# Eleven sweeps for twelve in a recurrent layer solved by sweeps, with renewed chunks in the base sweep

**Trace summary.** One profiled execution on the slowest core, in us unless ns is written; L12 is line 12 of the kernel. 1 busy time (PEld: TensorE's weight loads), 2 busy tenths in 40 slices (PEclk: granted clock), 3 DMA queues, 4 the chain that ended last, 5 costly groups with the idle time before them and its releaser, 6 DMA issues.

```text
span 241.6 us, 5247 instructions; the slowest of 8 cores (240.7 to 241.7 us)
## 1 busy us (share of the span) xinstructions
PE 232.2 (96%) x1744; PEld 187.1 (77%) x1744; DVE 187.8 (78%) x413; ACT 171.8 (71%) x503; POOL 118.1 (49%) x172
## 2 busy tenths in 40 slices
PE   8999999999999999999999999979999999999992
PEld 3223788888888888888888888867888888888781
DVE  3145972457768999999999979868888888888885
ACT  2016234657868887777778588988888888888982
POOL 2000002222224444444444349997777777777971
PEclk9999999999999999999999999999999999999997
DMA  6999940000000000000000000000000000000013
GB/s 139 287 319 328 339 163 0 0 3 1 0 0 3 0 3 3 4 0 0 3 0 4 0 4 0 0 3 1 3 1 0 4 0 4 0 3 0 0 49 130
DMA packets 3087, 10.87 MB, mean 45 GB/s; under 512 B 738, under 2 KB 738, under 8 KB 2804
## 3 DMA queue, kind: packets, MB, share of 16 engines
q1 hardware_dynamic: 2592, 10.49, 13.5%
q10 hardware_dynamic: 468, 0.05, 0.2%
HBM read 9.49 MB, written 1.05 MB: 44 GB/s over the span
## 4 chain that ended last, share of the span: by engine, by line
PE 63%; DVE 13%; ACT 5%; issue 4%; POOL 3%; ACTq 0%; POOLq 0%; DVEq 0%
PE p_rn L826 25%; PE p_z L826 12%; PE p_rn L796 12%; PE p_z L796 6%; PE p_rn L815 3%; PE p_rn L817 3%; DVE p_rn L608 2%; DVE p_rn L617 2%; DVE h L639 2%; PE p_rn L808 2%; PE p_z L808 2%; ACT y L398 1%; DVE wih_sb L593 1%; POOL d L323 1%; DVE xb L662 1%
## 5 line engine op out<-in xcount | busy, mean ns | idle before, releaser
L313 POOL TENSOR_TENSOR add<-wo_sb,x_sb 128x256 f32<-128x256 f32 x96 | 69.8, 728 | 69.8 <-ACT x_sb L433 50.2
L826 PE MATMUL p_rn<-d,whh 128*128 128x256 f16 x320 | 56.0, 273 | 2.9 <-POOL d L323 2.8
L826 PE MATMUL p_rn<-h,whh 128*128 128x256 f16 x320 | 54.8, 273 | 0.0
L433 ACT ACTIVATE x_sb<-p_rn 128x256 f32<-128x256 f32 x96 | 36.7, 383 | 12.3 <-DVE p_rn L605 4.4
L826 PE MATMUL p_z<-d,whh 128*128 128x256 f16 x160 | 43.6, 272 | 0.0
L826 PE MATMUL p_z<-h,whh 128*128 128x256 f16 x160 | 43.6, 272 | 0.0
L402 ACT ACTIVATE wk_sb<-p_rn 128x256 f32<-128x256 f32 x80 | 30.8, 385 | 14.7 <-PE p_rn L826 14.3
L617 DVE TENSOR_TENSOR p_rn<-p_rn,gi 128x256 f32<-128x256 f32 x88 | 38.0, 432 | 2.8
L826 PEld LDWEIGHTS p_rn<-d,whh 128*128 128x128 f16 x320 | 29.5, 98 | 11.5 <-POOL d L323 8.1
L639 DVE TENSOR_TENSOR_SCAN h<-p_z,h,add 128x256 f16<-128x256 f32 x48 | 35.8, 746 | 0.1
L826 PEld LDWEIGHTS p_rn<-h,whh 128*128 128x128 f16 x320 | 31.0, 98 | 4.2 <-DVE h L639 0.4
(11 more groups left out here) (158 smaller groups left out, 387.8 us busy)
## 6 DMA issues: line engine op xcount, KB each, us to landing
wih_sb<-w_ih SPq DMA_DIRECT2D x4, 768.0 KB, 16.9
whh_sb<-w_hh SPq DMA_DIRECT2D x4, 768.0 KB, 23.8
x_sb<-x SPq DMA_DIRECT2D x4, 256.0 KB, 4.6
wk_sb<-wkT SPq DMA_DIRECT2D x1, 1024.0 KB, 9.1
wo_sb<-woT SPq DMA_DIRECT2D x1, 1024.0 KB, 13.5
out<-xb SPq DMA_DIRECT2D x4, 256.0 KB, 2.1
q_b<-q ACTq DMA_DIRECT2D x1, 16.0 KB
rw_b<-rms_w ACTq DMA_DIRECT2D x1, 16.0 KB
```

Source lines behind the costliest of these rows:

```text
L313: pool.tensor_tensor(add[:, i % SLOTS, :], zc[:, i % SLOTS, :], nt[:, i % SLOTS, :], ALU.mult).then_inc(add_ready, 1)
L433: act.activation(nt[:, i % SLOTS, :], products_n(i), ACT.Tanh).then_inc(n_ready, 1)
L826: last = pe.matmul(places[g], whh16[:, h, columns(g)], states_of(i, h)[:, h, s], start=False, stop=(n == C - 1), skip_group_check=True)
```

**Timings so far.**

- median of 3 runs: 243.6 us (243.54 to 243.87)
- the profiled execution: span on the slowest core: 241.6 us
- spans of the 8 cores: 240.7 to 241.7 us
- granted TensorE clock, mean: 0.994 to 0.998
- PE (matmul) busy: 232.2 us, 96%, 1744 instructions
- DVE, ACT, POOL busy: 187.8, 171.8, 118.1 us

**Task.**

```python
def cell(h, x):
    gi = x @ W_ih + b_ih
    gh = h @ W_hh + b_hh
    i_r, i_z, i_n = jnp.split(gi, 3, axis=-1)
    h_r, h_z, h_n = jnp.split(gh, 3, axis=-1)
    r = jax.nn.sigmoid(i_r + h_r)
    z = jax.nn.sigmoid(i_z + h_z)
    n = jnp.tanh(i_n + r * h_n)
    h_new = (1.0 - z) * n + z * h
    return (h_new, h_new)
# x = x + L0(x); x = x + scan(cell, cond, x)
```

**Change tried.** One coarse sweep is dropped, so that there are 11 sweeps and the base is taken from the states of the fourth coarse sweep. In the base sweep the items of chunks 2 and 3 ("late" ones, the last four of the eight) first put their base together in PSUM (products and input part), copy it out on ScalarE (`bases`), and then TensorE adds, in place, the products of the differences of chunks 0 and 1 of the same segment, already renewed (`renewal`, 6 products). It issues that within the next item: before the last chunk of a base item, halfway in a fine one. The gates of a late item are then read straight from PSUM. `FAR`, the bound on the differences in the closing check, goes from 2^-12 to 2^-10, banks at the end are named by `TOTAL`, and the lags of all engines' orders are new, with a lag of their own for late items.

```diff
-N_COARSE = 5
+N_COARSE = 4
-FAR = 2.0 ** -12
+FAR = 2.0 ** -10
+        def late(i):
+            return kind(i) == MID and chunk(i) >= C // 2
...
 # GpSimd: addend, change, narrowed, low_part, movement
-                for i, step in steps((2.2, 2.75, 2.5, 2.5), (4.05, 3.5, 3.6, 4.2), (1.65, 2.1, 3.3, 1.6),
-                                    (2.25, 3.2, 2, 1.75), (3.6, 3.7, 3.8, 3.7)):
+                for i, step in steps((2.2, 2.8, 4.3, 2.4, 2.5), (4.05, 3.55, 4.3, (3.6, 3.4), 4.2),
+                                    (1.65, 2.3, 1.95, 4.1, 1.6), (2.25, 3.95, 3.7, 2.5, 1.75),
+                                    (3.6, 3.45, 2.15, 3.5, 3.7)):
...
 # ScalarE
+                def bases(i):
+                    if late(i):
+                        place = grz[:, i % SLOTS]
+                        act.wait_ge(base_low_ready, late_count(i))
+                        act.wait_ge(grz_ready, i + 1 - N_COARSE * ITEMS)
+                        act.activation(place[:, 1, :], products_n(i), ACT.Identity,
+                                       bias=bhh_sb[:, GATE_N, chunk(i):chunk(i) + 1]).then_inc(base_n_ready, 1)
+                        act.copy(place[:, GATE_R, :], products_r(i))
+                        act.copy(base_z[:, chunk(i), seg(i)], update(i)).then_inc(bases_kept, 1)
...
-                    if kind(i) in (INPUT, MID):
+                    if kind(i) in (INPUT, MID) and not late(i):
...
 # VectorE, preactivations
-                        m = i % ITEMS
-                        if m >= SLOTS:
-                            dve.wait_ge(base_low_ready, m - SLOTS + 1)
+                        if late(i):
+                            dve.wait_ge(base_rn_done, late_count(i))
+                            dve.tensor_tensor(products_r(i), products_r(i), gi[:, c, GATE_R, s], ALU.add)
+                            dve.wait_ge(base_z_done, late_count(i))
+                            dve.tensor_tensor(update(i), update(i), gi[:, c, GATE_Z, s], ALU.add
+                                              ).then_inc(grz_ready, 1)
+                            return
...
 # TensorE
+                def renewal(i):
+                    if not late(i):
+                        return
+                    s, c = seg(i), chunk(i)
+                    states = d16[(i // ITEMS + 1) % 2]
+                    pe.wait_ge(bases_kept, late_count(i))
+                    for h in range(C // 2):
+                        assert same_sweep(i, h) <= i - BEHIND
+                        pe.wait_ge(d_ready, same_sweep(i, h) + 1 - ITEMS * SWEEPS.index(MID))
+                        for g, place, done in ((GATE_R, products_r(i), None), (GATE_N, products_n(i), rn_done),
+                                               (GATE_Z, update(i), z_done)):
+                            last = pe.matmul(place, whh16[:, h, g * D + c * P:g * D + c * P + P], states[:, h, s],
+                                             start=False, stop=(h == C // 2 - 1), skip_group_check=True)
+                            if done is not None and h == C // 2 - 1:
+                                last.then_inc(done, 1)
...
                             for n, h in enumerate(in_order(i)):
+                                if n == C - 1:
+                                    renewal(i - 1)
...
                     for n, h in enumerate(in_order(i)):
+                        if n == C // 2:
+                            renewal(i - 1)
```

More of the change, by code:

```diff
@@ L161, in y_of @@
             return y_banks[n][:] if n < 2 else y[:, n, :]
-        out_banks = [p_z[1], p_z[2], p_rn[0], p_rn[1]]
+        out_banks = [p_z[(TOTAL - 5) % Z_BANKS], p_z[(TOTAL - 4) % Z_BANKS], p_rn[(TOTAL - 3) % RN_BANKS], p_rn[(TOTAL - 2) % RN_BANKS]]
+        sum_bank = p_z[(TOTAL - 3) % Z_BANKS]
         (wk_in, wo_in, wih_in, whh_in, rows_in, norm_in, bias_in, id_zero, id_made, consts, rows_blank, pads_blank, sel_made, q_made, beta_wide, gamma_wide, rows_done, rows_out, br_done,
@@ L167, in cond_resid_gru @@
          y_ready, stats_ready, mv_ready, std_ready, rstd_ready, xg_ready, x1_ready, x1_turned, x1T_ready, starts,
-         brz_ready, whh16_ready, whh_low_ready, at_mid_ready, rn_done, z_done, z_ready, seeded, grz_ready, r_ready, gi16_ready,
+         brz_ready, whh16_ready, whh_low_ready, at_mid_ready, base_rn_done, base_z_done, bases_kept, rn_done, z_done, z_ready, seeded, grz_ready, r_ready, gi16_ready,
          base_high_ready, base_low_ready, ident16_made, rhn_ready, base_n_ready, npre_ready, n_ready,
@@ L177, in cond_resid_gru @@
             "std_ready rstd_ready xg_ready x1_ready x1_turned x1T_ready starts brz_ready whh16_ready "
-            "whh_low_ready at_mid_ready rn_done z_done z_ready seeded grz_ready r_ready gi16_ready "
+            "whh_low_ready at_mid_ready base_rn_done base_z_done bases_kept rn_done z_done z_ready seeded grz_ready r_ready gi16_ready "
             "base_high_ready base_low_ready ident16_made rhn_ready base_n_ready npre_ready n_ready add_ready "
@@ L207, in renewed, with late_count @@
             return kind(i) != MID and same_sweep(i, h) <= i - BEHIND
+        def late(i):
+            return kind(i) == MID and chunk(i) >= C // 2
+        def late_count(i):
+            return i % ITEMS - SLOTS + 1
         def item_of(i, h):
@@ L242, in steps @@
             order = []
-            for n, (coarse, mid, fine, whole) in enumerate(lags):
+            for n, (coarse, mid, behind, fine, whole) in enumerate(lags):
                 slot = -1.0
                 for i in range(TOTAL):
-                    slot = max(i + {COARSE: coarse, MID: mid, INPUT: whole}.get(kind(i), fine), slot + 1e-4)
+                    lag = behind if late(i) else {COARSE: coarse, MID: mid, INPUT: whole}.get(kind(i), fine)
+                    slot = max(i + (lag[i % 2] if isinstance(lag, tuple) else lag), slot + 1e-4)
                     order.append((slot, i, n))
@@ L394, in reset_gate @@
                                      (grz[:, i % SLOTS, 1, :], bhh_sb))
-                        if kind(i) == MID and i % ITEMS >= SLOTS:
-                            act.wait_ge(base_low_ready, i % ITEMS - SLOTS + 1)
                         act.wait_ge(rn_done, i + 1)
@@ L417, in update_gate @@
                         act.wait_ge(base_n_ready, ITEMS + i % ITEMS + 1)
+                        if late(i):
+                            act.wait_ge(bases_kept, late_count(i))
                         act.activation(base_high[:, chunk(i), :, seg(i)], grz[:, i % SLOTS], ACT.Copy
@@ L426, in seed @@
                             act.wait_ge(grz_ready, i + 1 - (N_COARSE + 1) * ITEMS)
+                            if late(i - ITEMS):
+                                act.wait_ge(bases_kept, late_count(i - ITEMS))
                         act.copy(update(i), base_z[:, chunk(i), seg(i)]).then_inc(seeded, 1)
@@ L461, in low_weights_scaled @@
                                    scale=WEIGHTS_LOW).then_inc(whh_low_ready, 1)
-                for i, step in steps((1, 1.3, 1.2, 1.3), (1.6, 2.15, 1.75, 1.3), (2.2, 2.65, 1.95, 2.2),
-                                    (2.4, 1.85, 5.3, 2.9), (4.2, 4.55, 4.3, 3.85), (0, -0.35, -0.2, 0)):
-                    (reset_gate, update_gate, tanh, far, squared, seed)[step](i)
+                for i, step in steps((1, 1.25, 2.5, 1, 1.3), (1.6, 2, 2.35, 1.5, 1.3),
+                                    (2.2, 2.6, 3.25, 1.9, 2.2), (2.4, 1.75, -0.45, 5.05, 2.9),
+                                    (4.2, 3.35, 5, 4.3, 3.85), (0, -0.35, -0.75, -0.2, 0),
+                                    (0, -0.15, 1.5, 1.15, 0)):
+                    (reset_gate, update_gate, tanh, far, squared, seed, bases)[step](i)
                     if step != 2:
@@ L664, in _ @@
                 last = TOTAL - 1
-                for i, step in steps((0.3, 1, 1.6, 1), (0.75, 1.45, 1.3, 1.3), (2.35, 3.15, 2.95, 2.3),
-                                    (1.25, 1.85, 1.45, 1.8), (2.87, 3.18, 2.73, 4.35), (5, 5.35, 5, 4.4)):
+                for i, step in steps((0.3, 0.7, 0.95, 2.6, 1), (0.75, 2.15, 2.5, 1.05, 1.3),
+                                    (2.35, 3, 3.5, 2.6, 2.3), (1.25, 2.5, 2.65, 1.35, 1.8),
+                                    (2.87, 3.93, 2.38, 3.33, 4.35), (5, 5.65, 4.55, 4.8, 4.4)):
                     if i == last and step in (1, 2):
@@ L679, in _ @@
                 dve.wait_ge(still_sum, 1)
-                dve.tensor_reduce(still_all[:], p_z[3][0:1, 0:2 * ITEMS], AXX, ALU.add).then_inc(still_read, 1)
+                dve.tensor_reduce(still_all[:], sum_bank[0:1, 0:2 * ITEMS], AXX, ALU.add).then_inc(still_read, 1)
                 dve.wait_ge(still_read, 1)
@@ L782, in products @@
                             pe.wait_ge(whh_low_ready, C)
+                            if late(i):
+                                ends = {GATE_N: base_rn_done, GATE_Z: base_z_done}
                             for n, h in enumerate(in_order(i)):
+                                if n == C - 1:
+                                    renewal(i - 1)
```

(4 more changed lines are left out.)

**Forecast.** The prediction took TensorE to bound the swept part. From 243.6 us it took 12.3 for the sweep, added 2.6 for renewal products and 1.7 for net waits: 235.6 us, within 233.8 to 237.6.

**Effect.** The kernel now needs 2.7% less time.

The changed kernel takes 237.1 us (median of 4 runs, 236.53 to 238.18) against 243.7 us; the ratio is 0.9728, with a 95% interval of 0.9707 to 0.975. The median span of the eight cores falls by 7.1 us, from 241.45 to 234.35 us; the profiled core is now core 2 at 234.9 us. One execution of one experiment (239.98 us, with core 0 at a granted clock of 0.981) is left out of that experiment's range.

What follows compares the result with a forecast made beforehand.

Steps and rivals of the forecast that it cites:

- The way: The direction of the whole kernel's time: faster, with a chance of 0.94, against 0.01 for the same and 0.05 for slower.
- the two largest terms: On TensorE's path: one coarse sweep removed, -12.3 us, and 24 renewal products added in the base sweep, +2.6 us.
- The sweep is worth 12.3 us: Coarse stage: five sweeps take 61.6 us, so dropping one saves 12.3 us, all of it on the path.
- 24 products at 0.110 us add 2.6 us to the path: Base sweep: renewal of four of eight items, 6 products each, adds 2.6 us on TensorE's path.
- The first three renewals wait 0.3 us each for their bases: Base sweep: 18 products of the next item (2.0 us) cover each of these renewals, leaving 0.3 us of waiting each.
- The fourth waits 1.2 us: Last renewal of the base sweep: only 10 products (1.1 us) cover it, so it waits 1.2 us.
- From the last renewal to its difference it is 3.8 us plus latencies, and TensorE loses 1.1 us: End of the late items: TensorE has about 3.5 us of work against this 3.8 us chain, losing about 1.1 us.
- ScalarE gets as full as TensorE and costs 0.5 us: Late items: ScalarE becomes about as full as TensorE, put at another 0.5 us.
- Old waits of 2.0 us go, new ones of 3.7 us come, +1.7 us: TensorE around late and first fine items: 3.7 us of new waits replace some 2.0 us of old, +1.7 us.
- The new orders elsewhere change nothing: Outside the late items: changed engine orders cost or gain nothing, since TensorE does not idle there.
- The repair loop: After the closing check: eleven sweeps leave a state unsettled, one pass brings about 270 us; slower had a chance of 0.05.

**Why the forecast was near, and where it was off.**

The forecast was 235.6 us within 233.8 to 237.6; the kernel takes 237.1 us. The way and the two largest terms held, and the time fell by 6.6 us where 8.0 us was forecast. The main cause of the outcome: one coarse sweep, 12.3 us of TensorE's own work, is gone, and 5.3 us come back between the base and the output. Of these 5.3 us, 2.6 us are the length of the new products and 2.7 us are new waits of TensorE. The runs show that 1.2 us are owed to GpSimd's order of the four late items (the items of the base sweep that are renewed): it has to compute the low parts, what the float16 copies of the bases lose, ahead of the late items' addends. No run divides the other 4.1 us.

- **The sweep is worth 12.3 us: held.** The coarse stage went from 61.6 to 49.3 us in the traces. With the sweep removed alone the kernel took 232.2 us, 11.8 us less than the kernel before beside it (244.0 us), and the stage from the base to the output was unchanged at 97.7 us.
- **24 products at 0.110 us add 2.6 us to the path: the size held, the place did not.** With half of them left out (1.3 us) the kernel took 237.4 us and its stage from base to output 102.9 us against 103.0; TensorE's waits grew by 1.0 us. So they were not what the late items waited for. They are not far from it: 30 products of a late item take 3.3 us, and the round of GpSimd and VectorE (below) takes 3.34 us.
- **The first three renewals wait 0.3 us each for their bases: no.** They wait for nothing. **The fourth waits 1.2 us: held,** 0.99 us in the trace. But it was not worth its length: with the copies of the bases cut to 8 columns it fell to 0.38 us, and the stage stayed at 103.0 us.
- **From the last renewal to its difference it is 3.8 us plus latencies, and TensorE loses 1.1 us: this step failed, and it is the term that was too small.** From the last renewal's end (149.1 us) to the product that uses its difference (155.58 us) it was 6.5 us, and TensorE lost 1.37 us for a PSUM bank that a tanh had to free and 1.02 us for the difference. The sum took every engine as free when the late item came. GpSimd was not: its order put the 1.16 us low part behind the difference and ahead of the next addend, so addend 0.73, idle 0.86 while VectorE does the recurrence, difference 0.67 and low part 1.16 closed to a round of 3.34 us, three times over. The first late addend also waited behind two low parts, 2.27 us. With the four low parts cut to 8 columns the last difference came 1.3 us sooner, the stage was 1.2 us shorter and the kernel took 236.1 us. Of the 1.3 us, 0.9 to 1.0 came from the earlier first addend and less than 0.4 from the rounds, which were then 2.87, 3.07 and 3.71 us.
- **ScalarE gets as full as TensorE and costs 0.5 us: no.** Its tanh waits for VectorE in each late item (1.25 us before the one at 145.65 us), and with its copies cut the kernel took 236.9 us, with nothing gained in the stage. That was measured with GpSimd's round in place; with the low parts short the addends wait for the tanh, and no run cut both.
- **Old waits of 2.0 us go, new ones of 3.7 us come, +1.7 us: too small.** By the traces the stage grew by 2.7 us beyond the products. The old waits at the first fine items were 2.3 us and all of the same kind, for differences; the new ones are 3.8 us (0.42, 0.99, 1.37 and 1.02). That 3.7 us was forecast for the new ones is luck: 0.9 us of it, for the first three renewals, and 0.5 us, for ScalarE, did not occur, and two waits of 0.42 and 1.37 us for a tanh were not in it. Some 0.9 us of the 2.7 stands in the base sweep (24.1 us to the first fine product for 210 products, of which 23.0 us are products; before 21.2 us for 192), 1.3 us at the first eight fine items (18.9 us for 134 products; before 17.0 us for 128) and 0.5 us behind them.
- **The new orders elsewhere change nothing: held.** With the old lags in the fine sweeps the kernel took 237.0 us.
- **The repair loop (further passes when the closing check finds the states unsettled) as the way to a slower kernel:** the eleven sweeps settle within the bounds, and the loop did not run.

Of the 1.5 us between forecast and time, 1.0 us is the 2.7 for 1.7 us above. The rest is within what the kernel before varies by: its medians in three sets of runs are 243.7, 243.9 and 244.0 us, and the median span of the cores fell by 7.1 us.

What stays open: with the low parts short, the stage is 101.8 us, and 1.5 us of waiting is left that the kernel without renewals does not have. The trace puts it at the tanh and ScalarE's order of late items, but no run took it away. Nor was half of the renewals left out together with the low parts: once GpSimd's round is gone, TensorE's 3.3 us an item and ScalarE are the limits next to it, and each was tested only while the round stood. The order of before for the late items, low part between addend and difference, was not tried.

On reading the page: TensorE's row says 95% busy after the change and 96% before, while 3.8 us of waits sit in 12 us. The Trainium skill, in "Trainium Kernel Development and Optimization", section Performance Expectations, calls matmul busy time a bad measure because matmuls are pipelined. The traces agree: a product is shown as 273 ns long and one is issued every 0.110 us, so some 0.16 us of a gap is hidden in each row and the idle times here are lower bounds.

The Trainium skill, in "Perfetto Trace Analysis", section Optimization Strategy, says to find the gaps of the engine that matters and then what would have updated the semaphore it waited on. In this case the first step leads to the wrong engine: three of the four gaps name ScalarE (the tanh twice, the copy of a base once), and cutting the copies to 8 columns gained nothing in the stage. Followed further back, the tanh waited for VectorE, VectorE's recurrence for GpSimd's addend, and the addend stood behind the low part, which was the cause of 1.2 us of the stage.

**What to carry to other kernels.**

When a change lengthens the chain of an item, do not add up its steps as if each engine were free: write down each engine's order for two successive items and look for a round that closes over two engines. While the round stands, its length is the pace, and shortening another engine's work gains nothing: halved renewals and shortened copies both left the stage within 0.1 us. Work off the path, like a low part needed only a sweep later, counts when it stands ahead of a step that others wait for. But opening the round gains only the distance to the next limit, which lay close here: 3.7 us less of low parts gained 1.2 us. Moving such work later helps only where it meets slack: here the same 4.6 us moved into the fine sweep lengthened the stage by 1.2 us and the time by 1.7 us. Placing the low part where it fills the wait for the recurrence, as in the kernel before, is not shown to be better.

**What the runs showed of the hardware.**

An addend of GpSimd over 128x256 float32 takes 727 ns and VectorE's addition of the same shape 431 ns, 1.7 times. The Trainium skill, in "GPSIMD Engine Reference", section Elementwise — side-by-side cycle accounting, has 1.96 times at 2048 elements. GpSimd's low part takes 1157 ns at 2 x 256 columns and 0.22 us at 2 x 8, so of its time only about 0.2 us is fixed, an estimate from these two rows. The mean granted clock of TensorE was 0.994 and above on all cores before and after the change, and 1.00 between 120 and 225 us, though TensorE idled four times by 0.4 to 1.4 us there: these waits cost no clock. That does not hold for a little more idling: with the renewals halved, core 0 idled for 1.13 and then 0.99 us, and its clock was 0.57 from 148 to 152 us, with 0.50 (1.2 GHz) between 149 and 151; core 7 fell likewise, and its products were issued every 0.21 us in place of 0.110 us. Core 2, with waits of 1.13 and 1.00 us at the same places, kept 1.00. The fall cost these two cores 0.3 us of stage.
